# A layer's modulation folded into its projection weights, conditioning vectors loaded first, and seven gather buffers instead of four

### What does this kernel compute?

```python
mod = (silu(L0_c) @ L0_wmod).reshape(1, 6, 1, -1)
sa, ca, ga, sb, cb, gb = (mod[:, i] for i in range(6))
h = layernorm(x) * (1 + ca) + sa
q, k, v = h @ Wq + bq, h @ Wk + bk, h @ Wv + bv       # per head
w = irfft(rfft(q, axis=1) * conj(rfft(k, axis=1)))    # mean over heads, channels
top_w, top_lag = top_k(w, 22)
x = x + ga * (sum_k(top_w[k] * roll(v, -top_lag[k])) @ Wo + bo)
h = layernorm(x) * (1 + cb) + sb
e = argmax(h @ Wg + bg)                               # one of 8 experts
x = x + gb * (relu(h @ W1[e] + b1[e]) @ W2[e] + b2[e])
# layer 1: linear attention with 8 heads, then a shared and 15 routed experts
```

### Which lines change?

Of layer 0, the copy of the DFT into hT is no longer scaled, and the add of 128 sa on hT is gone. Wq, Wk and Wv are scaled by 1 + ca into wqkv_s instead, and sa_0, zero but for its first 16 columns, adds the shift by one more product per projection. The two conditioning vectors are loaded by the first two transfers of ScalarE's queue into a one-partition tile, and TensorE turns each into a column with a product against a one. TensorE's modulation products move from ahead of the DFT to between its second and third batch, and products without use (keep_busy) stand ahead of the DFT and after its first and third batch. On GpSimd the index iota and the clearing of gb come after the gate. In the expert stage xb has seven buffers, each with a semaphore, and a gather waits for the block seven before it; the loops over the blocks are written out in full on all engines.

```diff
+NX = 7
...
+        crow = sb("crow", [1, 2, C])
...
+        sa_0 = sb("sa_0", [P, P])
+        wqkv_s = sb("wqkv_s", [P, 3, C])
...
-        xb = sb("xb", [P, 4, C])
+        xb = sb("xb", [P, NX, C])
...
+            e = load_w1(*block_of(4))
+            for b in range(4, NB0):
+                ahead = load_w1(*block_of(b + 1)) if b + 1 < NB0 else None
+                load_w2(*block_of(b), e)
+                e = ahead
...
+            for l in range(2):
+                eng.dma_start(crow[0:1, l, :], a[f"L{l}_c"]).then_inc(ld_rows, 16)
             eng.dma_start(tab[:, 0:NFIRST], a["table"][:, 0:NFIRST]).then_inc(ld_tab, 16)
-            for at, src in ((ROW_C0, a["L0_c"]), (ROW_C1, a["L1_c"])):
-                eng.dma_start(rows[at:at + 1, :], src).then_inc(ld_rows, 16)
             for l in range(2):
                 eng.dma_start(wmod[:, l, :], a[f"L{l}_wmod"]).then_inc(ld_mod, 16)
...
-            def scaled(b):
-                eng.wait_ge(modc_ok, 1)
-                return eng.activation(hT[:, :, 4 * b:4 * b + 4], ps[:, b, :].rearrange("c (j m) -> c m j", m=P), ACT.Copy, scale=modc[:, 0, 1:2])
-
-            layer_norm(1, scaled, lag=4)
+            layer_norm(1, lambda b: eng.activation(hT[:, :, 4 * b:4 * b + 4], ps[:, b, :].rearrange("c (j m) -> c m j", m=P), ACT.Copy), lag=1)
             eng.wait_ge(cols_up, 2)
-            eng.activation(cols[:, 2:NROWS], ps[:, 6, 2:NROWS], ACT.Copy).then_inc(cols_ok, 1)
+            eng.activation(cols[:, :], ps[:, 6, 0:NROWS], ACT.Copy).then_inc(cols_ok, 1)
...
+            for b in range(NB0):
+                relu_a(*block_of(b))
+                if b == 5:
+                    sine(1)
...
-            eng.memset(gb[:, :, :], 0.0).then_inc(fill_ok, 1)
+            eng.memset(sa_0[:, :], 0.0).then_inc(fill_ok, 1)
...
+            eng.wait_ge(gate_ok, 1)
             eng.iota(pos, pattern=[[1, T]], base=0, channel_multiplier=0).then_inc(fill_ok, 1)
-
-            eng.wait_ge(gate_ok, 1)
+            eng.memset(gb[:, :, :], 0.0).then_inc(fill_ok, 1)
...
             def gather(b):
-                if b >= 4:
-                    eng.wait_ge(xT_up, b - 3)
-                eng.indirect_dma_start(out=xb[:, b % 4, :], out_offset=None, in_=zd,
-                                       in_offset=bass.IndirectOffsetOnAxis(ap=gid[:, b:b + 1], axis=0)).then_inc(ld_xb[b % 4], 16)
+                if b >= NX:
+                    eng.wait_ge(xT_up, b - NX + 1)
+                eng.indirect_dma_start(out=xb[:, b % NX, :], out_offset=None, in_=zd,
+                                       in_offset=bass.IndirectOffsetOnAxis(ap=gid[:, b:b + 1], axis=0)).then_inc(ld_xb[b % NX], 16)
...
-            for b in range(7):
+            for b in range(NX):
                 gather(b)
             eng.wait_ge(sid_ok, 1)
             for b in range(NB0):
-                if b + 7 < NB0:
-                    gather(b + 7)
+                if b + NX < NB0:
+                    gather(b + NX)
                 scatter(b)
...
+            eng.wait_ge(fill_ok, 1)
+            eng.wait_ge(ld_rows, 2 * 16)
+            for l in range(2):
+                mm = eng.matmul(ps[:, 6, l:l + 1], crow[0:1, l, :], ones[0:1, 0:1], start=True, stop=True)
+            mm.then_inc(cols_up, 1)
             eng.wait_ge(ld_tab, 16)
-            eng.wait_ge(ld_rows, 2 * 16)
-            eng.transpose(ps[:, 6, 0:2], rows[0:2, :], ident[0:2, 0:2]).then_inc(cols_up, 1)
-            eng.wait_ge(silu_ok, 1)
-            eng.wait_ge(ld_mod, 32)
-            for l in range(2):
-                for k, part in enumerate((0, 1, 3, 4)):
-                    mm = eng.matmul(ps[:, 4, 4 * l + k:4 * l + k + 1], wmod[:, l, part * C:part * C + C],
-                                    silu_c[:, l:l + 1], start=True, stop=True)
-            mm.then_inc(mod_up, 1)
-
-            for j in range(J):
-                z_ready(eng, 1, j // 4)
-                mm = eng.matmul(ps[:, j // 4, (j % 4) * P:(j % 4 + 1) * P], z[:, j, :], dft, start=True, stop=True)
-                if j % 4 == 3:
-                    mm.then_inc(hT_up, 1)
+            keep_busy(4, 7)
+
+            for b in range(4):
+                z_ready(eng, 1, b)
+                for j in range(4 * b, 4 * b + 4):
+                    mm = eng.matmul(ps[:, b, (j % 4) * P:(j % 4 + 1) * P], z[:, j, :], dft, start=True, stop=True)
+                mm.then_inc(hT_up, 1)
+                if b == 1:
+                    eng.wait_ge(silu_ok, 1)
+                    eng.wait_ge(ld_mod, 32)
+                    for l in range(2):
+                        for k, part in enumerate((0, 1, 3, 4)):
+                            mm = eng.matmul(ps[:, 4, 4 * l + k:4 * l + k + 1], wmod[:, l, part * C:part * C + C],
+                                            silu_c[:, l:l + 1], start=True, stop=True)
+                    mm.then_inc(mod_up, 1)
+                elif b < 3:
+                    keep_busy(2, 7)
...
-            eng.wait_ge(hT_all, 1)
+            eng.wait_ge(hT_ok, 4)
+            eng.wait_ge(ws_ok, 1)
...
-                    mm = eng.matmul(ps[:, first + b, :], wqkvo[:, w, :], hTf[:, 512 * b:512 * b + 512], start=True, stop=b > 0)
+                    mm = eng.matmul(ps[:, first + b, :], wqkv_s[:, w, :], hTf[:, 512 * b:512 * b + 512], start=True, stop=b > 0)
                     if b == 0:
+                        eng.matmul(ps[:, first, 0:J], wqkvo[:, w, :], sa_0[:, 0:J], start=False, stop=False)
...
-                mm = eng.matmul(ps[:, 4 + g // 4, (g % 4) * P:(g % 4 + 1) * P], hTf[:, g * P:g * P + P], wqkvo[:, 2, :],
+                mm = eng.matmul(ps[:, 4 + g // 4, (g % 4) * P:(g % 4 + 1) * P], hTf[:, g * P:g * P + P], wqkv_s[:, 2, :],
                                 start=True, stop=g > 0)
                 if g == 0:
+                    eng.matmul(ps[:, 4, 0:C], sa_0[:, :], wqkvo[:, 2, :], start=False, stop=False)
...
-                wait_if(eng, ld_xb[slot_], 16 * (rnd + 1))
+                wait_if(eng, ld_xb[b % NX], 16 * (b // NX + 1))
                 wait_if(eng, xT_ok, b - 1)
-                eng.transpose(ps[:, u, 0:P], xb[:, slot_, 0:C], ident).then_inc(xT_up, 1)
+                eng.transpose(ps[:, u, 0:P], xb[:, b % NX, 0:C], ident).then_inc(xT_up, 1)
...
+            for b in range(NB0 + 2):
+                if b < NB0:
+                    turn(*block_of(b))
+                if 1 <= b <= NB0:
+                    up(*block_of(b - 1))
+                if b >= 2:
+                    down(*block_of(b - 2))
...
-            eng.wait_ge(hT_ok, 4)
             eng.wait_ge(modc_ok, 1)
-            eng.tensor_scalar(hTf[:, 0:J], hTf[:, 0:J], sa128[:, 0:1], None, ALU.add).then_inc(hT_all, 1)
+            eng.wait_ge(fill_ok, 3)
+            eng.wait_ge(ld_att, 8 * 16)
+            eng.tensor_scalar(sa_0[:, 0:J], ones[:, 0:J], sa128[:, 0:1], None, ALU.mult)
+            eng.tensor_scalar(wqkv_s[:, :, :], wqkvo[:, 0:3, :], modc[:, 0, 1:2], None, ALU.mult).then_inc(ws_ok, 1)
```

More of the change, by code:

```diff
@@ L134 @@
 NFIRST = COLS["dft"][0] + P
-ROW_C0, ROW_C1, ROW_SB1, ROW_EB1 = 0, 1, 2, 3
+ROW_SB1, ROW_EB1 = 0, 1
 ROW_QB = ROW_EB1 + E1
@@ L284, in build, with block_of @@
         ytok = nc.dram_tensor("ytok", (T + NB0 * P, C), F32).ap()
-        def block_of(it, v, back):
-            c = 3 + v - back
-            return 4 * it + c, c % 4, it + c // 4
+        def block_of(b):
+            return b, b % 4, b // 4
         SC_BANK = (0, 2, 6)
@@ L392, in build @@
         (in_0, in_1, in_2, in_3, ld_tab, ld_tab2, ld_rows, ld_mod, ld_att, fill_ok, dve_seq, pool_seq, cols_up, cols_ok,
-         silu_ok, mod_up, modc_ok, gate_ok, var_ok, std_ok, nmr_ok, zV_ok, zA_ok, hT_up, hT_ok, hT_all,
+         silu_ok, mod_up, modc_ok, gate_ok, var_ok, std_ok, nmr_ok, zV_ok, zA_ok, hT_up, hT_ok, ws_ok,
          q_ok, k_ok, prod_up, prod_ok, v0_up, v0_ok, lagf_up, lagf_ok, lag_up, lag_ok,
@@ L397, in build @@
          ld_mod ld_att fill_ok dve_seq pool_seq cols_up cols_ok silu_ok mod_up modc_ok
-         gate_ok var_ok std_ok nmr_ok zV_ok zA_ok hT_up hT_ok hT_all q_ok k_ok prod_up prod_ok v0_up v0_ok lagf_up
+         gate_ok var_ok std_ok nmr_ok zV_ok zA_ok hT_up hT_ok ws_ok q_ok k_ok prod_up prod_ok v0_up v0_ok lagf_up
          lagf_ok lag_up lag_ok candd_ok call_up cnt_ok cnt_up g_ok gprev_up gx_ok gh_up gh_ok toep_up
@@ L403, in build @@
          bhotT_ok, b1all_ok, perm_up, gid_ok, sid_ok, st_rows, xT_up, xT_ok, b1_ok, h_up, hA_ok, hV_ok, y_up,
-         y_ok, ld_w1_0, ld_w1_1, ld_w1_2, ld_w1_3, ld_w2_0, ld_w2_1, ld_w2_2, ld_w2_3, ld_xb_0, ld_xb_1, ld_xb_2, ld_xb_3,
+         y_ok, ld_w1_0, ld_w1_1, ld_w1_2, ld_w1_3, ld_w2_0, ld_w2_1, ld_w2_2, ld_w2_3, ld_xb_0, ld_xb_1, ld_xb_2, ld_xb_3, ld_xb_4, ld_xb_5, ld_xb_6,
          st_y_0, st_y_1, st_y_2, st_y_3) = (sem(n) for n in """
@@ L407, in build @@
          b1all_ok perm_up gid_ok sid_ok st_rows xT_up xT_ok b1_ok h_up hA_ok hV_ok y_up y_ok
```

(23 more changed lines are left out.)

### What does the profiler show before the change?

How to read it: one execution, slowest core, us unless ns; L and a number is a source line. 1 busy time by engine, 2 the same in 40 slices (tenths; PEclk the granted TensorE clock), 3 DMA queues, 4 the chain that set the end, 5 groups by cost and what they waited for, 6 DMA issues and landing times.

```text
span 387.5 us, 7875 instructions
## 1 busy us (share of the span) xinstructions
PE 338.6 (87%) x2567; PEld 289.3 (75%) x2567; DVE 274.5 (71%) x920; ACT 148.7 (38%) x286; POOL 80.2 (21%) x88
## 2 busy tenths in 40 slices
PE   0999998997899899467997999868699999999994
PEld 0949677685699888455897665657499999999994
DVE  1755649978576465589867888599726878787867
ACT  3578235333035122436950022355305253534440
POOL 5050000000677777700480000000000000000000
PEclk9999689968599999979999899989869999999998
DMA  8600000110698989130000000100001000000002
GB/s 257 241 0 3 0 2 0 46 65 0 194 285 251 275 256 266 46 123 2 1 2 1 3 2 3 29 1 2 0 2 28 15 27 14 27 14 27 14 1 108
DMA packets 26867, 25.50 MB, mean 66 GB/s; under 512 B 3394, under 2 KB 20976, under 8 KB 26712
## 3 DMA queue, kind: packets, MB, share of 16 engines
q1 hardware_dynamic: 24932, 21.22, 17.7%
q0 software_dynamic: 1472, 3.02, 2.8%
q10 hardware_dynamic: 436, 0.92, 0.6%
HBM read 21.53 MB, written 3.60 MB: 65 GB/s over the span
## 4 chain that ended last, share of the span: by engine, by line
PE 68%; DVE 19%; DMA 6%; ACT 3%; issue 2%; POOL 1%; ACTq 0%; DVEq 0%; SPq 0%
PE ps L1188 12%; PE ps L1179 10%; PE ps L821 5%; PE ps L996 4%; PE ps L1006 4%; PE ps L1043 3%; DMA xb<-zd,gid 3%; PE ps L1102 3%; DVE stats L1243 2%; DVE x L1610 2%; PE ps L856 2%; PE ps L1090 2%; DVE z_id L1256 2%; PE ps L1207 2%; PE ps L1113 2%
## 5 line engine op out<-in xcount | busy, mean ns | idle before, releaser
L1610 DVE SCALAR_TENSOR_TENSOR x<-ps,cw,x 128x128 f32<-128x128 f32 x240 | 63.4, 342 | 17.1 <-PE ps L1188 17.1
L733 ACT ACTIVATE space_b<-ps,ebs 128x512 f32<-128x512 f32 x64 | 42.3, 689 | 62.9 <-PE ps L1179 62.8
L1188 PEld LDWEIGHTS ps<-ew2g,space_b 128*128 128x128 f32 x480 | 55.7, 192 | 1.1
L1188 PE MATMUL ps<-ew2g,space_b 128*128 128x128 f32 x480 | 55.8, 275 | 0.0
L821 PE MATMUL ps<-tab 128*128 128x256 f32 x154 | 47.3, 461 | 7.6 <-DVE x L1460 7.6
L1179 PE MATMUL ps<-space_r 128*128 128x512 f32 x192 | 48.0, 399 | 1.3 <-ACT space_b L733 1.3
L821 PEld LDWEIGHTS ps<-tab 128*128 128x128 f32 x154 | 34.6, 236 | 14.9 <-issue 9.5
L811 POOL TENSOR_TENSOR ew2g<-ew,gate 128x128 f32<-128x128 f32 x16 | 7.3, 458 | 164.4 <-PE ps L1207 88.2
L1179 PEld LDWEIGHTS ps<-space_r 128*128 128x128 f32 x192 | 34.9, 188 | 8.5 <-ACT space_b L733 1.8
L770 POOL DMA_INDIRECT xb<-zd,gid x23 | 24.2, 1053 | 63.5 <-DVE gid L1393 55.7
L671 ACT ACTIVATE space_d<-ps,b1b 128x128 f32<-128x128 f32 x46 | 14.4, 365 | 44.5 <-PE ps L996 44.5
(11 more groups left out here) (295 smaller groups left out, 575.3 us busy)
## 6 DMA issues: line engine op xcount, KB each, us to landing
space_c<-L_ffn_W SPq DMA_DIRECT2D x46, 256.0 KB, 4.2
tab<-table SPq DMA_DIRECT2D x1, 1950.5 KB, 10.5
ew<-L_ffn_eW SPq DMA_DIRECT2D x30, 64.0 KB, 1.8
x<-L_attn_hidden_states SPq DMA_DIRECT2D x2, 512.0 KB, 5.2
zd<-z_id SPq DMA_DIRECT2D x4, 256.0 KB, 2.5
z_id<-ytok SPq DMA_DIRECT2D x4, 256.0 KB, 3.7
out<-x SPq DMA_DIRECT2D x4, 256.0 KB, 2.4
wmod<-L_wmod ACTq DMA_DIRECT2D x2, 384.0 KB, 6.6
```

The lines of the kernel that those rows point to most:

```text
L733: eng.activation(hid[:, u, 512 * b:512 * b + 512], ps[:, b, :], ACT.Relu, bias=ebs[:, u:u + 1]).then_inc(hid_ok, 1)
L1188: mm = eng.matmul(ps[:, 4 + b, (j % 4) * P:(j % 4 + 1) * P], hid[:, u, j * P:j * P + P], ew2g[:, u, :], start=True, stop=True)
L1610: r = eng.scalar_tensor_tensor(out=x[:, j, :], in0=ps[:, 4 + b, (j % 4) * P:(j % 4 + 1) * P], scalar=w, in1=x[:, j, :], op0=ALU.mult, op1= ...
```

### What were the times without the change?

| | |
|---|---|
| time, median of 3 runs | 392.25 us (387.43 to 394.26) |
| profiled execution, its own time | 389.4 us |
| span of the profiled execution | 387.5 us |
| mean granted TensorE clock | 0.931 of full speed |
| TensorE busy (matmul) | 338.6 us, 87% |
| VectorE busy | 274.5 us, 71% |
| ScalarE busy | 148.7 us, 38% |
| GpSimd busy | 80.2 us, 21% |
| DMA | 25.50 MB, mean 66 GB/s |

### What did the forecast say?

TensorE was taken to bound the first stage and GpSimd the expert stage. Terms of -0.3 and -1.6 us sum to -1.9 us; the forecast was centred at 390.0 us, range 386.0 to 394.5.

### What happened to the run time?

The kernel now needs 0.79% more time.

| | before | after |
|---|---|---|
| median of 20 runs | 388.39 us (385.73 to 394.26) | 391.64 us (388.69 to 395.64) |
| ratio | | 1.0079, 95% interval 1.0049 to 1.0108 |
| profiled execution, its own time | 389.4 us | 393.37 us |
| span | 387.5 us | 391.3 us |
| mean granted TensorE clock, profiled | 0.931 | 0.927 |

The account below looks back on a forecast made before the run.

Parts of the forecast that it names:

- The first stage comes to -0.3 us: Layer norm to first projection: start at about 19.5 against 20.23 before; net -0.3 us, between -2 and +2.
- the added products: Projections of the first stage: three small extra products cost some 0.4 us.
- TensorE binds: First stage: all TensorE work in one queue sets the pace; last DFT group ends near 18 to 19 us.
- Loading the vectors first: Start of the first stage: conditioning vectors loaded first let ScalarE's square root start earlier, giving back about 2.1 us.
- The eight filler products: TensorE's queue in the first stage: eight products, 0.9 us each at the lower clock, 0.43 at the full one.
- The expert stage gives 1.6 us: Expert stage: GpSimd bounds; seven buffers remove gather waits, last gather moves forward 1.3 to 1.7 us; net -1.6 us.
- The unrolled loops change nothing: Expert stage: written-out loops have no effect while GpSimd paces.
- The strongest way to slower: Modulation products amid DFT lower TensorE's clock before query and key products (8.2 us): about 398 us; over 2% slower: 0.05.

### Why was the prediction wrong?

The main cause: the new first stage puts ScalarE's copies of the DFT products inside the layer norm. ScalarE works its queue in order: in the trace its copy waited 3.12 us for TensorE while the second batch was ready to be normalised behind it, and VectorE waited for ScalarE's square root in turn (2.65 us for the third). The third and fourth square roots came at 14.57 and 17.25 us, and the first projection product at 21.90 us. With the copies moved behind the layer norm, and nothing else, they came at 11.97, 14.17 and 20.11 us, and the changed kernel went from 1.0079 of before to 1.0021; the new first stage without the rest of the change went from 1.0114 to 0.9959. Put at one mean granted clock (0.93, by straight lines through all executions; the time falls by about 2.1 us for each 0.01 more), the copies cost 1.8 us of the change's 2.3, and 1.4 us of the 1.6 of the first stage alone. The Trainium skill, PSUM — Partial Sum Buffer, section "Engine vs sequencer instructions", says that the queues of ScalarE and VectorE are strict FIFO; the 3.12 us wait of the copy in front of a normalisation whose inputs were ready agrees.

- *The first stage comes to -0.3 us, with the projection at about 19.5.* Wrong, and this is the step that turned the sum: the wait of ScalarE's copies for TensorE, inside the layer norm, had no term in it. The stage measured +1.67 at the first projection product (21.90 against 20.23), and +2.14 at the first copy behind the q, k and v products (39.80 against 37.66). The 0.47 between the two is the added products, which the forecast had at 0.4. With the copies moved out the start is 0.12 us early instead of the forecast 0.7, and the copy behind the products still 0.35 us late (38.01 against 37.66).
- *TensorE binds, and its last DFT group ends near 18 to 19.* Wrong for this kernel: the group ended at 20.9, and TensorE had waits of 0.68 and 0.29 us for ScalarE inside the DFT. With the copies moved out TensorE does bind, and the group ended at 19.1. I summed TensorE's queue and let the layer norm run at its old pace of 2.2 us per batch; that the copies had moved from behind the layer norm to between its batches stood in the diff (lag 4 to lag 1), and I gave it no price.
- *Loading the vectors first gives 2.1 us to the layer norm.* Half of it: the first square root came at 7.80 instead of 8.98. The vectors landed at about 4.5 us instead of 6.4, but the two small products took 1.0 us where one transpose had taken 0.25. ScalarE's table load of 1.28 us still stood ahead of the square root. The DFT table, now behind the vectors in the queue, landed at 7.9 us, where TensorE had used it from 6.5, and the fillers wait for it.
- *The eight filler products (products without use) are a cost in TensorE's queue.* They were, but they gave back more. Without them the kernel took 397.75 us, at equal clock 4.3 us more than with them; the projection started at 25.9 us, and DFT groups took 2.05 us each up to 24 us. TensorE got to its full pace by 13 us with them, at about 16 in the kernel before, and only after 25 without. The rows of the granted clock show 1.00 for all these stretches, so here the pace is read from the length of equal products. The Trainium skill, TensorE: Matmul & The Clock Gate, Part 1, says that the throttled state is the default and activity lifts it, and warns that the trace's clock events are not always reliable; the groups of 2.05 us under a granted clock of 1.00 agree with both.
- *The expert stage gives 1.6 us, as the waits of the fifth and eighth gather go and the pace stays.* Right in mechanism, over-sized. The stage was 1.4 us shorter in the profiled pair and 1.1 us as the mean of four kernels against four. With seven buffers and written-out loops alone the time was 1.0004 of before (0.9952 to 1.0056), too wide to show so little.
- *The unrolled loops change nothing.* True of the stage's length: with four buffers and written-out loops it took 64.52 us, against 64.68. Of the time it is not: put at one clock, that kernel took 0.7 us more than before, some 0.3 of it outside the profiled span.
- *The strongest way to slower: the clock falls amid the modulation products, about 398 us.* It didn't happen: they took 1.84 us instead of 3.54, at full pace, and the projection ran at full pace too.
- *390.0 us, 386.0 to 394.5.* The time of 391.64 us lies inside, but the forecast was a gain of 1.9 us, and the change lost 0.8%, clear of noise. That 390.0 came near is luck: the three executions of the kernel before that were at hand had a median of 392.25 us, and twenty gave 388.39, from which the same sum makes 386.5.

What stays open: put at one clock, the first stage alone costs 1.6 us and the expert stage alone, loops included, gives 0.3. That makes +1.3, while the whole change loses 2.3; the difference of 1.0 has a standard error of 0.4. It may lie in how the shifted stages fall against TensorE's clock: stretches with filler on the chain, at 37 to 50 us and 263 to 280 us, ran at 0.74 and 0.90 of the clock in one trace and 1.00 and 0.62 in the other. That was not tested.

### What carries over to other kernels?

When work moves between engines' queues, ask for each in-order queue what now stands in front of what: a copy that waits for one engine, put between the steps of a loop that runs over two others, adds its wait to every step of the loop. A filler product is judged by the pace of the useful products behind it and not by its own length. If executions of one kernel differ by more than the effect, compare stages within a trace, and times only at equal granted clock. Written-out loops are not free because their stage is no longer: look at the time outside the profiled span as well.

### What was not expected of the hardware?

- Equal products ran at about half pace, 2.05 us against 0.89 to 1.14 per DFT group, in stretches whose granted clock is given as 1.00; elsewhere lower pace is shown as such, as in the 0.50 of the kernel before at 42 to 46 us.
- Nearly the whole spread of a kernel's time goes with its mean granted clock: of the kernel before, seven executions at 0.950 to 0.952 took 385.8 us on average and twelve at 0.93 took 390.9. Over all kernels it is about 2.1 us for each 0.01.
- Filler that is off the chain at the full clock was on it at the lower one: in the kernel before 18 records took 5.69 us at 44 us, with the clock at 0.50 up to 46 us.
- Writing out the loops over 23 blocks left the stage's length alone (64.52 us against 64.68) and made the part of the time outside the profiled span 0.3 us longer (2.06 to 2.19 us against 1.78 to 1.91).
